# Image 0's embedding and the group means move to other PSUM banks, and small work changes its engine and its place

**Profile.** How to read it: one execution, slowest core, us unless ns; L and a number is a source line. 1 busy time by engine, 2 the same in 40 slices (tenths; PEclk the granted TensorE clock), 3 DMA queues, 4 the chain that set the end, 5 groups by cost and what they waited for, 6 DMA issues and landing times.

```text
span 211.5 us, 4392 instructions
## 1 busy us (share of the span) xinstructions
PE 183.5 (87%) x1338; PEld 103.0 (49%) x1338; DVE 159.7 (76%) x925; ACT 118.7 (56%) x206; POOL 82.4 (39%) x108
## 2 busy tenths in 40 slices
PE   7899987999999968999899769999978999799500
PEld 2335352347556645555466434555554577466400
DVE  2648993099999899998854799898987783296664
ACT  2156789674688669646728775544484422050092
POOL 1002823285424069922242699235255801420000
PEclk9999999556999999999999997999996999999955
DMA  5701000104653551592290352222519775220028
GB/s 168 291 1 1 2 3 0 3 18 82 53 78 73 55 81 22 130 123 50 55 100 2 61 139 52 51 53 51 98 5 51 158 95 99 53 50 0 2 99 298
DMA packets 44402, 14.83 MB, mean 70 GB/s; under 512 B 41812, under 2 KB 42452, under 8 KB 44376
## 3 DMA queue, kind: packets, MB, share of 16 engines
q1 hardware_dynamic: 43512, 14.14, 37.0%
q10 hardware_dynamic: 864, 0.40, 0.7%
HBM read 4.02 MB, written 2.13 MB: 29 GB/s over the span
## 4 chain that ended last, share of the span: by engine, by line
issue 39%; POOL 29%; PE 20%; ACT 7%; DVE 4%; ACTq 0%; DVEq 0%; POOLq 0%
POOL H L668 14%; PE pt L396 5%; PE pg L353 5%; PE po L417 4%; POOL tp L649 3%; POOL tr L643 3%; POOL xp L637 2%; POOL xn L654 2%; POOL low L663 2%; POOL xr L631 2%; DVE xn L953 2%; PE pg L319 1%; PE pg L327 1%; PE pg L338 1%; POOL xn L619 1%
## 5 line engine op out<-in xcount | busy, mean ns | idle before, releaser
L750 DVE MAX8 cand<-key 128x8 f32<-128x64 f32 x512 | 81.1, 210 | 2.1 <-ACT key L540 1.4
L377 PEld LDWEIGHTS pt<-xp,H 128*128 128x128 bf16 x768 | 45.8, 99 | 22.6 <-issue 17.1
L377 PE MATMUL pt<-xp,H 128*128 128x128 bf16 (+1 forms) x768 | 50.9, 223 | 2.0 <-issue 1.9
L540 ACT ACTIVATE key<-pg 128x512 f32<-128x512 f32 x64 | 35.0, 592 | 29.1 <-PE pg L353 29.0
L353 PE MATMUL pg<-right,left 64*128 64x512 f32 x128 | 48.8, 696 | 2.6 <-ACTq L510 1.2
L548 ACT ACTIVATE sign<-key,thr 128x1024 bf16<-128x1024 f32 x32 | 36.6, 1145 | 13.7 <-DVE thr L776 13.7
L396 PE MATMUL po<-HT,tp 128*128 128x512 bf16 x144 | 36.7, 402 | 1.0 <-issue 0.6
L663 POOL TENSOR_SCALAR low<-cs 128x1 f32<-128x1 f32 x32 | 6.0, 187 | 74.8 <-ACT sign L548 73.9
L668 POOL TENSOR_SCALAR H<-sign 128x1024 bf16<-128x1024 bf16 x32 | 33.4, 1043 | 2.5
L353 PEld LDWEIGHTS pg<-right,left 64*128 64x128 f32 x128 | 14.5, 202 | 16.9 <-issue 8.6
L396 PEld LDWEIGHTS po<-HT,tp 128*128 128x128 bf16 x144 | 13.3, 102 | 16.8 <-issue 3.5
(11 more groups left out here) (85 smaller groups left out, 206.6 us busy)
## 6 DMA issues: line engine op xcount, KB each, us to landing
out<-xn SPq DMA_DIRECT2D x7, 256.0 KB, 2.1
dvb<-inv_rows SPq DMA_DIRECT2D x3, 512.0 KB, 4.3
x_sb<-x SPq DMA_DIRECT2D x1, 1024.0 KB, 5.6
x_sb<-x SPq DMA_DIRECT2D x1, 512.0 KB, 3.3
HT<-H SPq DMA_TRANSPOSE x32, 3.1
x_sb<-x SPq DMA_DIRECT2D x1, 256.0 KB, 3.1
x_sb<-x ACTq DMA_DIRECT2D x1, 256.0 KB, 3.4
out<-xn SPq DMA_DIRECT2D x2, 128.0 KB, 2.5
```

The costliest lines, as they stand in the source:

```text
L377: mm = pe.matmul(pt[:, j // T_BLOCKS, at:at + wide], lhs, x_cols(b, t, q, wide), start=(t == 0 and j % T_BLOCKS == 0 and q == 0), stop=(t ...
L540: act.activation(key[:, k % KEYS, cols], pg[:, h, :], ACT.Copy).then_inc(s["drained"], 1)
L750: ins = dve.max(cand[:, k % 2, c, :], key[:, k % KEYS, c * CHUNK:(c + 1) * CHUNK])
```

**Old kernel.**

| | us |
|---|---|
| time, median of 3 runs | 210.9 (209.96 to 216.31) |
| the profiled execution's own time | 213.27 |
| span of its profile | 211.5 |
| TensorE busy (matmul) | 183.5 (87%) |
| VectorE busy | 159.7 (76%) |
| ScalarE busy | 118.7 (56%) |
| GpSimd busy | 82.4 (39%) |
| first key block drained | 16.65 |
| last ScalarE mask pass ends | 178.55 |
| last scatter ends, last gather begins | 185.85, 187.9 |
| last gather ends | 198.5 |

**Computes.**

```python
v = group_norm(x)                       # x: (4, 128, 32, 32), groups of 4 channels
x_flat = v.reshape(4, 128, 1024).transpose(0, 2, 1)
emb = einsum('bnc,ec->bne', x_flat, dist_w)             # 32 wide
sq = sum(emb * emb, -1)
d2 = sq[:, :, None] + sq[:, None, :] - 2 * einsum('bne,bme->bnm', emb, emb)
dist = sqrt(clip(d2, 0))
idx = top_k(-dist, 24)                                  # 24 nearest of 1024
adj = (mask of idx) & (dist <= 10) | eye                # 1024 x 1024 per image
X_lin = x_flat @ fc_w.T + fc_b
Dv, De = adj.sum(2), adj.sum(1)
out = (adj / De) @ adj.T / Dv @ X_lin + x_flat
o = batch_norm(out) * gamma + beta                      # over all four images
result = x + o * sigmoid(o)
```

**Change tried.**

- Image 0's embedding goes to `po`, and no longer to `pg`, where the keys are made. The sums of the groups of images 2 and 3 go to `pt`, and no longer to `po`; the filler too.
- Image 0's `left` and `right` are copied by ScalarE and VectorE in half sets of rows and columns, so that the first key block needs only a part of each.
- The statistics of images 2 and 3 are taken before the first `candidates`, and their group sums are asked for in step 0 and not in steps 2 to 4.
- `self_noise` runs on GpSimd, and VectorE waits for it once per image.
- GpSimd makes the last mask before it adds the residual of image 2. For images 0 and 1, the second half of the output is taken in step 4 and not in step 2, and its statistics in step 7 and not in step 5.
- The batch-norm factors take one dependent VectorE instruction less between square root and use.

```diff
-        g_sums = [misc, misc, po[:, 0, :]]
+        g_sums = [misc, misc, pt[:, 0, :]]
+
+        def emb_bank(b, h):
+            return (pg if b > 0 else po)[:, h, :]
 
         block = ctx.enter_context(nc.Block())
...
@@ -345,9 +350,17 @@
                     if t == 0:
 
                         pe.wait_ge(s["r_made"], 2 * b + h + 1)
-                        pe.wait_ge(s["l_made"], 2 * b + 1)
-                    if t == TH and h == 0:
-                        pe.wait_ge(s["l_made"], 2 * b + 2)
+                    if b == 0:
+                        if (t, h) == (0, 0):
+                            pe.wait_ge(s["l_first"], 1)
+                        if (t, h) == (0, 1):
+                            pe.wait_ge(s["l0_made"], 1)
+                        if (t, h) == (1, 0):
+                            pe.wait_ge(s["l0_made"], 2)
+                        if (t, h) == (TH, 0):
+                            pe.wait_ge(s["l0_made"], 3)
+                    elif t % TH == 0 and h == 0:
+                        pe.wait_ge(s["l_made"], 2 * (b - 1) + t // TH + 1)
                     bank_free(p, h)
...
@@ -414,7 +428,7 @@
             def keep_busy(n):
 
                 for i in range(n):
-                    pe.matmul(po[:, i % 2, :], filler[:, 0:P], filler[:, :], start=True, stop=True,
+                    pe.matmul(pt[:, 1, :], filler[:, 0:P], filler[:, :], start=True, stop=True,
                               skip_group_check=True)
...
@@ -431,11 +445,13 @@
             fill_key(0, 0)
             group_variances(1, 1, 2)
             fill_key(0, 1)
+            group_means(2, 2, B)
             keep_busy(2)
             fill_x(0)
             fill_key(0, 2)
             keep_busy(3)
             fill_key(0, 3)
+            group_variances(2, 2, B)
             keep_busy(3)
             for b in range(B):
                 for t in range(TILES):
@@ -462,10 +478,6 @@
                             fill_key(bb, tt)
                     if k < LAG:
                         keep_busy(3)
-                    if k == 2:
-                        group_means(2, 2, B)
-                    if k == 3:
-                        group_variances(2, 2, B)
...
+
+            def copy_left(b, rows, a, z):
+                return act.activation(left[rows, b % 2, a:z], emb_bank(b, a // HALF)[rows, a % HALF:a % HALF + z - a],
+                                      ACT.Identity, scale=cst[rows, C_LR:C_LR + 1], bias=cst[rows, C_LR + 1:C_LR + 2])
+
+            def first_operands():
+
+                act.wait_ge(s["n_filled"], 1)
+                copy_left(0, slice(SECOND, P), 0, HALF).then_inc(s["l0_made"], 1)
+                act.wait_ge(s["l_first"], 1)
+                copy_left(0, slice(0, SECOND), P, HALF).then_inc(s["l0_made"], 1)
+
+            def first_operands_end():
+                act.wait_ge(s["n_filled"], 2)
+                act.wait_ge(s["r_made"], 2)
+                copy_left(0, slice(0, P), HALF, N).then_inc(s["l0_made"], 1)
...
@@ -567,10 +595,11 @@
 
             group_sd(0, 0, 1)
             squares(0)
-            operands(0)
+            first_operands()
             drain_key(0, 0)
             group_sd(1, 1, 2)
             drain_key(0, 1)
+            first_operands_end()
             drain_x(0)
             drain_key(0, 2)
             x_middle(0)
@@ -578,10 +607,10 @@
             for b in range(B):
                 for t in range(TILES):
                     k = b * TILES + t
-                    if k == 4:
-                        group_sd(2, 2, B)
                     if k > 0:
                         mark(k - 1)
+                    if k == 1:
+                        group_sd(2, 2, B)
                     if b > 0 and t == T_STEP:
                         t_high(b - 1)
...
@@ -668,6 +697,19 @@
                 pool.tensor_scalar(H[:, k % HS, :], sign[:, k % SIGNS, :], -1.0, -0.5, ALU.add, ALU.mult)\
                     .then_inc(s["clipped"], 1)
 
+            def self_noise(b):
+
+                pool.wait_ge(s["norm_in"], 16 * (b + 1))
+                if b > 0:
+                    pool.wait_ge(s["noise_made"], 3 * b)
+                pool.tensor_scalar(vast[:, :], nsq[:, b, :], -SELF_MOST / SELF_NOISE, LOWEST, ALU.is_lt, ALU.mult)\
+                    .then_inc(s["noise_made"], 1)
+                pool.tensor_scalar(noise[:, b, :], nsq[:, b, :], SELF_NOISE, HIGHEST, ALU.mult, ALU.min)\
+                    .then_inc(s["noise_made"], 1)
+                pool.wait_ge(s["noise_made"], 3 * b + 2)
+                pool.tensor_tensor(noise[:, b, :], noise[:, b, :], vast[:, :], ALU.add).then_inc(s["noise_made"], 1)
+
+            self_noise(0)
             pool.wait_ge(s["gscale"], 2)
...
@@ -680,12 +722,14 @@
                     k = b * TILES + t
                     if k > 0:
                         adjacency(k - 1)
-                    if k == EMB_STEP - 1:
+                    if k == 4:
                         pool.wait_ge(s["gscale"], 3)
                         pool.wait_ge(s["x_in23"], 16)
                         normalise(2)
-                    if k == EMB_STEP:
+                    if k == 5:
                         normalise(3)
+                    if t == TILES - 2 and b + 1 < B:
+                        self_noise(b + 1)
                     if t == X_STEP + 1 and b + 1 < B:
...
@@ -696,11 +740,11 @@
                         t_low(b - 1)
                     if b > 1 and t == 0:
                         residual(b - 2, 0)
-                    if b > 1 and t == 3:
+                    if b > 1 and t == T_STEP + 2:
                         residual(b - 2, 1)
-            residual(B - 2, 0)
             adjacency(ALL - 1)
-            residual(B - 2, 1)
+            for h in range(2):
+                residual(B - 2, h)
 
         @block.vector
...
@@ -727,21 +771,17 @@
 
             def group_scale(k, a, z):
                 dve.wait_ge(s["gmean"], k + 1)
-                dve.tensor_tensor(gn_dm[:, a:z], gn_mv[:, a:z, 0], g_sums[k][:, 0:z - a], ALU.subtract)
-                link(dve.tensor_scalar(gn_nm[:, a:z], g_sums[k][:, 0:z - a], -1.0, None, ALU.mult))
-                link(dve.tensor_tensor(gn_q[:, a:z], gn_dm[:, a:z], gn_dm[:, a:z], ALU.mult))
-                dve.tensor_tensor(gn_q[:, a:z], gn_q[:, a:z], gn_mv[:, a:z, 1], ALU.add).then_inc(s["gdm"], 1)
+                moved = signal(dve.tensor_tensor(gn_dm[:, a:z], gn_mv[:, a:z, 0], g_sums[k][:, 0:z - a], ALU.subtract))
+                signal(dve.tensor_scalar(gn_nm[:, a:z], g_sums[k][:, 0:z - a], -1.0, None, ALU.mult))
+                dve.wait_ge(s["step"], moved)
+                for b in range(a, z):
+                    ins = dve.scalar_tensor_tensor(gn_q[:, b:b + 1], gn_dm[:, b:b + 1], gn_dm[:, b:b + 1],
+                                                   gn_mv[:, b:b + 1, 1], ALU.mult, ALU.add)
+                ins.then_inc(s["gdm"], 1)
 
...
@@ -771,8 +811,8 @@
                         ahead(4 * r + 2, 4 * r + 4)
                         dve.wait_ge(s["step"], replaced)
                         src = dst
-                if k == 0:
-                    self_noise(0)
+                if t == 0:
+                    dve.wait_ge(s["noise_made"], 3 * (b + 1))
                 dve.tensor_scalar(thr[:, k % THRS:k % THRS + 1], top[:, 2, 7:8], LAST_IN, noise[:, b, t:t + 1],
                                   ALU.max, ALU.min).then_inc(s["limited"], 1)
                 for kk in RELEASE[k]:
...
@@ -882,30 +922,28 @@
             dve.wait_ge(s["x_in1"], 16)
             dve.wait_ge(s["step"], group_stats(1, 2))
             group_moments(1, 2)
+            dve.wait_ge(s["x_in23"], 16)
+            group_stats(2, 3)
             for h, cols in halves():
+                rows = slice(h * SECOND, (h + 1) * SECOND)
                 dve.wait_ge(s["n_filled"], h + 1)
-
-                dve.wait_ge(s["l_made"], h + 1)
-                dve.tensor_scalar(right[:, 0, cols], pg[:, h, :], cst[:, C_LR + 2:C_LR + 3], cst[:, C_LR + 3:C_LR + 4],
-                                  ALU.mult, ALU.add).then_inc(s["r_made"], 1)
+                dve.tensor_scalar(right[rows, 0, cols], emb_bank(0, h)[rows, :], cst[rows, C_LR + 2:C_LR + 3],
+                                  cst[rows, C_LR + 3:C_LR + 4], ALU.mult, ALU.add).then_inc(s["r_made"], 1)
+                if h == 0:
+                    dve.tensor_scalar(left[rows, 0, 0:P], emb_bank(0, h)[rows, 0:P], cst[rows, C_LR:C_LR + 1],
+                                      cst[rows, C_LR + 1:C_LR + 2], ALU.mult, ALU.add).then_inc(s["l_first"], 1)
             group_scale(1, 1, 2)
+            dve.wait_ge(s["step"], group_stats(3, B))
+            group_moments(2, B)
             candidates(0, range(CHUNKS))
             group_inverse(1, 1, 2)
             for b in range(B):
                 for t in range(TILES):
                     k = b * TILES + t
-                    if k == TILES - 2:
-                        self_noise(1)
-                    if b > 0 and b + 1 < B and t == TILES - 1:
```

(68 more changed lines are left out.)

**Predicted.** It took VectorE and TensorE to share the bound from step 3, after TensorE and ScalarE at the start. Terms 3 + 1.5 + 0.8 + 1.3 = 6.6 us, 6.4 kept, gave 204.5 us, range 199.5 to 209.0 us.

**Outcome.** The kernel now needs 2.8% less time.

| | before | changed |
|---|---|---|
| median us | 211.69 (209.96 to 216.31, 4 runs) | 205.54 (205.07 to 207.18, 4 runs) |
| ratio | | 0.9723, 95% interval 0.9669 to 0.9776 |
| span of the profile | 211.5 | 203.8 |
| TensorE busy, 1338 products in both | 183.5 | 177.9 |
| VectorE busy | 159.7 | 156.1 |

The change makes the kernel 6.15 us faster by the medians, and 5.9 us (4.7 to 7.0) by the ratio. The kernel before varied between 209.5 and 217.3 us in all its runs. The variants varied by 0.3 to 2.9 us, and places_back by 6.1 us. The changed kernel was timed in another batch than its variants. So the parts are judged by the traces, of which there is one for each kernel, and the medians only confirm them.

A forecast was written before the change was run, and what follows sets the result against it.

The forecast's parts named there:

- The group sums of images 2 and 3: From step 3, 45 to 60 us: asking for them in step 0 removes VectorE's 8.35 us wait; 3 us counted.
- The last mask before the residual: At the end: GpSimd idles 5.69 us, then adds a 1.26 us residual ahead of the mask's flag; reordering gives 1.3 us.
- 1.5 us between 60 and 80 us: Gain taken where TensorE idles 2.2 us up to 80 us and VectorE is busy 18.5 of 20.
- The first keys: At the start: they come about 0.8 us earlier, half the 1.66 us of VectorE's two copies after ScalarE's.
- the statistics: At the start: their 2.45 us move into idle time before the first keys.
- Batch-norm factors: The batch-norm instruction hides under the table load: 0 us.
- The other side: TensorE is the real bound, its clock falls longer; 2.1 us remain, less 2 us; ends at 211 us; no own chance given.

The follow-up runs named there:

- places_back: Changed kernel with the output's second half (images 0 and 1) in step 2, its residual in step 3, its statistics in step 5 again; 209.23 us.

**Why the prediction was right.**

It forecast 204.5 us and 205.54 were measured; its sum of 6.6 us stands against 6.15. The nearness is in part luck. Of its four terms (3, 1.5, 0.8 and 1.3 us), the first and the last name true causes, of which the first was sized too high, and one is 0. The main cause of the outcome is a small operation that stood in an engine's order ahead of something that TensorE needed, at three places, and the change takes all three away. Their prices, each from a variant or a pair of its own, add up to 4.2 us of the 6.15, less some 0.4 us that the earlier sums cost at the start.

- **The group sums of images 2 and 3, 1.9 us, the largest.** VectorE waited 8.35 us for a product that came late in TensorE's order. With filler that held TensorE's clock at 1.00 in image 0, the kernel before took 209.96 us, the changed kernel 203.62, and the changed kernel with late sums 206.15. Between the masks of steps 3 and 7 these took 17.29, 14.92 and 16.83 us. Most of the 8.35 us cost nothing, since ScalarE and TensorE reached step 3 only at 42 us anyway, as predicted. The prediction took 3 us, and the plain profiles show 3.0, but the whole change gains 2.4 at equal clock, and the sums 1.9 of it. Without filler the low clock mixes in: it lasted until 43 us after the change and until 51 us before, and a variant that differs only in its last step kept it until 48 us and came 1.7 us later. In two kernels in which it lasted 10 us, one with late and one with early sums, the steps differed by only 0.4 us. So how much of the 3.0 us in the plain pair is the wait and how much the clock is not settled.
- **GpSimd's residual in step 3 of image 2, 1.2 us, which the prediction did not name.** Put back, it delayed the mask of step 19 by 1.26 us and none before it. VectorE's own wait of 4.9 us in step 2, which went with the same edit, was worth nothing: it joined a wait for the same engine, 5.24 and 1.22 us became 6.13.
- **The last mask before the residual, predicted 1.3 us, measured 1.1.** With the old order put back the last gather started 2.85 us later, of which 1.72 us were there before the reordered stretch.
- **1.5 us between 60 and 80 us: wrong, it is 0.** This is the step that failed, "I take ... 1.5 us where TensorE idles 2.2 us up to 80 us". TensorE idled 2.2 us after the change too (17.81 us busy and 17.76 before), and from step 7 to step 13 the lead stayed at 3.39 us to 0.01. With six filler products in both kernels it stayed at 1.82 us up to step 18. VectorE was 18.5 us busy there before, and looked like the bound; with 13.6 us of work in that stretch the steps did not get shorter. 2.08 us of the idle time are one wait for a flag. ScalarE's mask pass for it stood behind ScalarE's copies, which waited for GpSimd's subtraction. The chain is the same in both kernels, and VectorE is not in it. The residual's 1.2 us stood in for this term in the sum, which is luck. ScalarE's lines, first of the kernel before, then of the changed kernel:

```profile
76.38 0.63 ACT L529 ACTIVATE xp<-xr 128x512 bf16<-128x512 f32 x1 [1.55 <-POOL xr L631]
...
78.00 1.13 ACT L548 ACTIVATE sign<-key,thr 128x1024 bf16<-128x1024 f32 x1
```

```profile
72.99 0.63 ACT L557 ACTIVATE xp<-xr 128x512 bf16<-128x512 f32 x1 [1.55 <-POOL xr L660]
...
74.61 1.13 ACT L576 ACTIVATE sign<-key,thr 128x1024 bf16<-128x1024 f32 x1
```

- **The first keys, predicted 0.8 us: 0.5 from the copies, and mostly lost again.** From the start of the normalised image to the end of the first key block's drain it took 8.20 us with the old copies, and 7.7 us in six variants that have the new ones. In the profile of the changed kernel it took 8.14 us. There VectorE's copy began at 12.14 us and ScalarE's at 11.52, since the early statistics stood in front of it and had themselves waited 0.72 us for their data. So the statistics did not move into idle time only. Counted in the same way up to the mask of step 0, the two variants with late sums gained 0.48 us and four with early sums 0.12 us, so the early sums take back 0.36 us. In the two profiles the mask of step 0 came 0.37 us earlier after the change, while it varied by 0.5 us between the variants with the new copies (27.8 to 28.3 us).
- **Batch-norm factors, predicted 0: 0.** In the changed kernel VectorE's last factor is ready at 193.86 us and the table load ends at 194.31. From the start of the last gather both kernels take 23.5 us to their end.
- **The other side, TensorE's clock falling longer, did not come.** It was a fair rival: two executions with the same instructions up to step 7 stood 1.7 us apart there by the clock alone. In the profiles the clock was low for a shorter time after the change, and 183.5 us of TensorE work became 177.9.

What these prices leave was not tried apart. In the pair whose clock was held in image 0, the lead at the last gather was 5.71 us. Of it 0.5 us arose in image 0 beside the sums, and 0.8 us by step 14, where both kernels had a stretch of low clock (76 to 79 us and 80 to 83 us), but not at the same point of the work.

**What to carry to other kernels.**

A long wait in a trace is worth only what arrives later at the engine that sets the pace: 8.35 us here were worth 1.9 at full clock, and 4.9 us were worth nothing, while an unremarkable 1.27 us operation ahead of a flag was worth nearly all of itself. So follow a wait to the operation that the pacing engine needs, and look at what stands in front of it in its own engine's order. And before a small result is asked for earlier, see that its inputs are early too: the early sums, put alone into the kernel before, made TensorE wait 1.70 us at the start and left the time at 211.8 us. With the self bounds off VectorE that wait was gone. Where the granted clock changes within the stretch in question, hold it in both kernels with filler and compare those.

**What the runs showed of the hardware.**

**The clock after a short idle time.** TensorE's granted clock went from 1.00 to 0.50 (2.4 to 1.2 GHz) within 2 us after an idle time of 1.2 us (35.2 to 36.4 us in the changed kernel), in all six kernels that had no extra filler products in that gap, and in none of the five that had them. The line behind the gap in the changed kernel:

```profile
36.38 3.41 PE L366 MATMUL pg<-right,left 64*128 64x512 f32 x4 [1.22 <-ACTq L538]
```

After idle times of 1.37 us at 118 us and 1.97 us at 154 us in the changed kernel the clock stayed at 1.00, so such a gap does not suffice. Back at 1.00 it was at 43 us in one kernel and at 48 us in another, which ran the same instructions at the same times until it fell (to 0.05 us). The Trainium skill, "TensorE: Matmul & The Clock Gate", Part 1, says of the slow products at a kernel's start that their number is run-variable, since it depends on the clock gate's phase at that moment. The trace agrees in kind, in the middle of a run: the low clock lasted 7 us in the one and 10 us in the other.

**Small VectorE operations beside GpSimd.** In the kernel before, the third operation of `self_noise`, 128x8, took 1.00 us at 22.15 us, and 0.20 us at 53.95 us:

```profile
22.15 1.00 DVE L744 TENSOR_SCALAR noise<-noise 128x8 f32<-128x8 f32 x1
```

At the first place it ended at 23.15 us, and GpSimd's two subtractions, 2.37 us from 20.76, ended at 23.13. The Trainium skill, "SBUF — State Buffer", "SBUF: two separate sides", says that the two engines share a pair of ports as an exclusive lock, which a VectorE operation needs if it runs in a mode with two ports or reads two inputs from SBUF, and that the loser waits for the whole instruction. The ends within 0.02 us agree; which mode the operation ran in, the trace does not show. So a small operation on VectorE's path took 1.00 us and not 0.20 beside a large one of GpSimd's.
